# One more Toeplitz slot, used ahead by the last group, and a prologue in another order

**Trace summary.** One profiled execution on the slowest core, in us unless ns is written; L12 is line 12 of the kernel. 1 busy time (PEld: TensorE's weight loads), 2 busy tenths in 40 slices (PEclk: granted clock), 3 DMA queues, 4 the chain that ended last, 5 costly groups with the idle time before them and its releaser, 6 DMA issues.

```text
span 661.0 us, 15356 instructions
## 1 busy us (share of the span) xinstructions
PE 535.7 (81%) x6162; PEld 402.8 (61%) x6162; DVE 524.6 (79%) x1217; ACT 400.9 (61%) x661; POOL 169.0 (26%) x234
## 2 busy tenths in 40 slices
PE   3002388777885657999999999999999999999993
PEld 2001276666675424677767777777777777776673
DVE  4989999999993476778888888888888888888443
ACT  2764375666631346766766766767766766767542
POOL 1899443232000022112212211302302212112000
PEclk9555779788896669999999999999999999999997
DMA  7900414454554623303313323222232223100001
GB/s 225 338 2 0 121 39 111 124 131 130 132 147 114 208 95 95 96 1 96 130 40 97 92 77 97 68 101 96 64 103 97 63 99 101 40 5 30 33 33 63
DMA packets 71922, 61.76 MB, mean 93 GB/s; under 512 B 1904, under 2 KB 69680, under 8 KB 71856
## 3 DMA queue, kind: packets, MB, share of 16 engines
q1 hardware_dynamic: 71856, 60.83, 30.5%
HBM read 52.17 MB, written 8.65 MB: 92 GB/s over the span
## 4 chain that ended last, share of the span: by engine, by line
PE 58%; DVE 5%; ACT 2%; POOL 1%; issue 1%; ACTq 0%; POOLq 0%
PE ps_f L1047 25%; PE ps_a L1030 23%; PE ps_z L1009 7%; PE ps_yT L998 2%; PE ps_hT L1019 2%; POOL rstd_c L874 1%; DVE xres L1145 1%; DVE w L1168 1%; DVE stats_c L1149 1%; DVE zproj L1111 1%; DVE yT L1107 0%; ACT hin L908 0%; DVE a L1164 0%; ACT a L925 0%; ACT a L928 0%
## 5 line engine op out<-in xcount | busy, mean ns | idle before, releaser
L1030 PE MATMUL ps_a<-hT,w 128*128 128x512 f16 x768 | 188.3, 382 | 3.8 <-ACT a L928 2.3
L1047 PE MATMUL ps_f<-w,a 128*128 128x256 f16 x1536 | 187.3, 273 | 0.0
L1047 PEld LDWEIGHTS ps_f<-w,a 128*128 128x128 f16 x1536 | 151.3, 98 | 28.3
L925 ACT ACTIVATE a<-ps_a,b_now 128x512 f16<-128x512 f32 x128 | 87.9, 687 | 119.7 <-PE ps_a L1030 119.3
L874 POOL TENSOR_TENSOR rstd_c<-var,minus_half_c 128x4 f32<-128x4 f32 x48 | 63.8, 1330 | 349.2 <-DVE var L1103 349.2
L1164 DVE TENSOR_TENSOR a<-a 128x512 f16<-128x512 f32 x128 | 87.0, 688 | 76.2 <-ACT a L928 75.8
L1030 PEld LDWEIGHTS ps_a<-hT,w 128*128 128x128 f16 x768 | 75.4, 99 | 70.2 <-ACT a L928 2.7
L928 ACT ACTIVATE a<-ps_a,b_now 128x512 f32<-128x512 f32 x128 | 87.2, 681 | 0.7 <-DVE a L1164 0.7
L399 PE MATMUL psT<-constants,tab 128*128 128x128 f32 x96 | 22.0, 370 | 55.1 <-DVE tab L550 40.2
L1009 PE MATMUL ps_z<-wp,yT 128*128 128x256 f16 x384 | 50.6, 285 | 8.8 <-DVE yT L1107 4.7
L399 PEld LDWEIGHTS psT<-constants,tab 128*128 128x128 f32 x96 | 14.2, 184 | 59.6 <-DVE tab L550 40.7
(11 more groups left out here) (170 smaller groups left out, 845.4 us busy)
## 6 DMA issues: line engine op xcount, KB each, us to landing
big<-kpad SPq DMA_DIRECT2D x8, 2048.0 KB, 10.2
w_raw<-in_L_ffn_w_dram SPq DMA_DIRECT2D x16, 1024.0 KB, 5.3
big<-in_L_attn_x_dram SPq DMA_DIRECT2D x8, 1024.0 KB, 11.6
xin<-in_L_attn_x_dram SPq DMA_DIRECT2D x16, 512.0 KB, 5.2
out_dram<-ff SPq DMA_DIRECT2D x16, 512.0 KB, 2.9
b<-in_L_ffn_b_dram SPq DMA_DIRECT2D x8, 128.0 KB, 4.7
kpad<-ksb SPq DMA_DIRECT2D x32, 4.0 KB
local<-in_const_dram SPq DMA_DIRECT2D x1, 290.0 KB, 3.2
```

The source lines that it names most:

```text
L925: act.activation(a16[:, k % 2, 0, f], ps_a[:, f % A_BANKS], ACT.Gelu_apprx_tanh, scale=1.0 / W_SCALE, bias=b)
L1030: last = pe.matmul(ps_a[:, f % A_BANKS], w1[:, k // 2, wk, h, f * P:(f + 1) * P], hT[:, k % 2, xk, h].rearrange("p t n -> p (t n)"), start ...
L1047: last = pe.matmul(ps_f[:, r, t], a16[:, k % 2, ak, f, tokens], w2[:, k // 2, wk, f], start=(t == 0 and f == 0 and n == 0), stop=(t == 1 a ...
```

**Timings so far.**

- time, median of 3 runs: 662.18 us (661.07 to 663.33)
- the profiled execution: its time, its span: 662.78 us, 661.0 us
- mean granted TensorE clock: 0.91
- busy: PE, VectorE (DVE), ScalarE (ACT), GpSimd (POOL): 535.7, 524.6, 400.9, 169.0 us
- DVE busy from 17 to 50 us, and from 50 to 82 us: 30.09 of 33, 30.60 of 32 us
- DVE busy from 98.5 to 115 us (a steady group): 15.81 of 16.5 us
- PE and DVE busy from 197.1 to 217.3 us: 10.84 and 6.09 of 20.2 us
- Toeplitz loads (big<-kpad): 8 of 2048 KB, median 10.2 us to landing

**Task.**

```python
# x: (8, 1024, 256); dt, A, C: one state space of 32 complex states per channel
K = 2.0 * einsum('dn,dnl->dl', C * (exp(dtA) - 1) / A, exp(dtA[:, :, None] * t)).real
y = irfft(rfft(layernorm(x), 2L) * rfft(K, 2L))[:L]     # a causal convolution over 1024 steps
x = x + layernorm(gelu(y) @ W.T + b)
tokens = layernorm(x).reshape(8 experts, 1024 tokens, 256)
h = gelu_tanh(tokens @ w1 + b1)                          # 256 -> 1024
x = x + layernorm(h @ w2 + b2)                           # 1024 -> 256
```

**Patch.** A second Toeplitz slot is laid over the parameters' temporaries (`temps`); groups take the two slots in turn, but the load for group g still waits for the products of group g - 1, except in the last group, whose load waits for those of group 5. In the last group the kernel values come before the transposes, their high half comes straight behind the Gelu, and the low half inside the recurrence of the group before. In the prologue the ten carry steps on VectorE stand behind the first scaling, the statistics of the last two sequences have a variance each, GpSimd makes all kernel weights in one pass and normalises no tile of the last chunk, ScalarE normalises these 8 tiles between the first group's evacuations, and two more tiles of sequence 5. The split of W on ScalarE and VectorE stands further back, and the first group's kernel values stand behind its states. `step`, `rprod` and `ksb` lie in a part of `big` that x leaves.

```diff
     ROUNDS = GQ // 2
-    SEGMENTS = (slice(0, 1), slice(1, 2), slice(2, 4), slice(4, 6), slice(6, 8))
-    SEGMENT_OF = (0, 1, 2, 2, 3, 3, 4, 4)
-    ACT_PARTS, POOL_PARTS, DVE_PARTS = 6, 3, 1
+    SEGMENTS = (slice(0, 1), slice(1, 2), slice(2, 4), slice(4, 6), slice(6, 7), slice(7, 8))
+    SEGMENT_OF = (0, 1, 2, 2, 3, 3, 4, 5)
+    ACT_PARTS, POOL_PARTS, DVE_PARTS = 7, 3, 1
...
+        spare = big[:, 7 * row:8 * row]
+        rprod = spare[:, 0:4 * GQ * B].rearrange("p (k q e b) -> p k q e b", k=2, q=GQ, e=2)
+        step = spare[:, 256:256 + 4 * Q].rearrange("p (k q e) -> p k q e", k=2, e=2)
+        ksb = spare[:, 512:512 + P].bitcast(F16).rearrange("p (t k) -> p t k", k=2)
+        toeps = [at.bitcast(F16).rearrange("p (d i k) -> p d i k", d=GC, k=2)
+                 for at in (big[:, 2 * row:4 * row], temps[:, 0:2 * row])]
...
-                if g > 0:
+                if g == G - 1:
+                    sp.wait_ge(toep_used, g - 1)
+                elif g >= 1:
                     sp.wait_ge(toep_used, g)
-                else:
-                    sp.wait_ge(norm_act, ACT_PARTS)
-                    sp.wait_ge(norm_pool, POOL_PARTS + B)
+                if g == 1:
+                    sp.wait_ge(late_done, CARRIES_AT)
+                    sp.wait_ge(out_of_w, 2)
+                if g == 0:
+                    sp.wait_ge(norm_act, ACT_PARTS + B)
+                    sp.wait_ge(norm_pool, POOL_PARTS)
                     sp.wait_ge(norm_dve, DVE_PARTS)
 
                 src = bass.AP(io["kpad"].tensor, g * (GC * 4 * P), [[2, P], [4 * P, GC], [1, 2 * P]])
-                sp.dma_start(toep.rearrange("s d i k -> s d (i k)"), src).then_inc(toep_in, 16)
+                sp.dma_start(toeps[g % 2].rearrange("s d i k -> s d (i k)"), src).then_inc(toep_in[g % 2], 16)
...
-            def kernel_weights(g):
-                if g == 0:
-                    pool.wait_ge(late_done, WEIGHTS_AT)
-                if g >= 2:
-                    pool.wait_ge(k_done, g - 1)
+            def kernel_weights():
+
+                pool.wait_ge(late_done, WEIGHTS_AT)
                 for k in range(2):
                     for half in range(2):
-                        tt(weights[:, g % 2, k, half::2, half * J:half * J + J],
-                           mask.unsqueeze(1).broadcast_to([P, HQ, J]),
-                           cw[:, k, g * GQ + half:(g + 1) * GQ:2].unsqueeze(2).broadcast_to([P, HQ, J]),
-                           ALU.mult).then_inc(w_ready, 1)
+                        tt(weights[:, k, half::2, half * J:half * J + J],
+                           mask.unsqueeze(1).broadcast_to([P, Q // 2, J]),
+                           cw[:, k, half:Q:2].unsqueeze(2).broadcast_to([P, Q // 2, J]), ALU.mult).then_inc(w_ready, 1)
...
+            reciprocal_root(0)
             pool.wait_ge(decay_ready, 2)
...
             assert steps[0] == LATE, steps[0]
-            reciprocal_root(0)
             reciprocal_root(1)
             magnitudes(0)
             reciprocal_root(2)
             normalise([(3, c) for c in range(3)])
             reciprocal_root(3)
+            reciprocal_root(4)
             normalise([(3, c) for c in range(3, C - 1)])
-            reciprocal_root(4)
-            normalise([(5, c) for c in SOON])
-            for b in range(B):
-                normalise([(b, C - 1)])
-            kernel_weights(0)
-            magnitudes(1)
-            kernel_weights(1)
-            for g in range(2, G):
+            reciprocal_root(5)
+            normalise([(5, c) for c in range(2, C - 1)])
+            kernel_weights()
+            for g in range(1, G):
                 magnitudes(g)
-                kernel_weights(g)
...
             act.activation(sn, w[:, 11], ACT.Sin)
             act.activation(hs, w[:, 11], ACT.Sin, scale=0.5).then_inc(centre_ready, 1)
@@ -360,28 +377,35 @@
             act.activation(pairs[:, 2, 1], w[:, 8], ACT.Sin, scale=-TWO_PI)
             act.wait_ge(centre_angle, 2)
             act.activation(pairs[:, 2, 0], w[:, 18], ACT.Sin, scale=-TWO_PI, bias=half_pi[:]).then_inc(centre_ready, 1)
+            normalise(0, SOON)
             trigonometry(0)
-            act.wait_ge(w_turned, 1)
+            for b in (1, 2, 4, 6):
+                normalise(b, SOON)
+            normalise(5, range(2))
+            normalise(7, range(4, C - 1))
+            for i in range(ROUNDS):
+                evacuate(0, i)
+                for b in (2 * i, 2 * i + 1):
+                    normalise(b, (C - 1,))
+            upper_x(0)
+            upper_k(0)
+            trigonometry(1)
             act.activation(sh["wp"][:, 0], ps_w, ACT.Copy, scale=W_SCALE).then_inc(w_hi, 1)
             act.activation(sh["bias"][:], ps_bias, ACT.Copy)
             act.activation(sh["b1"][:], ps_b1, ACT.Copy).then_inc(out_of_w, 1)
-            for b in (0, 1, 2, 4, 6):
-                normalise(b, SOON)
-            normalise(7, range(4, C - 1))
-            for g in range(-1, G + 1):
+            trigonometry(2)
+            for g in range(G + 1):
                 if there(g - 1):
                     gelu(g - 1)
-                for i in range(ROUNDS):
-                    if there(g + 1):
+                if g + 1 == G - 1:
+                    upper_k(g + 1)
+                if there(g + 1):
+                    for i in range(ROUNDS):
                         evacuate(g + 1, i)
-                    if there(g + 1) and i == 0:
-                        upper_k(g + 1)
-                if there(g + 1):
+                        if i == 0 and g + 1 < G - 1:
+                            upper_k(g + 1)
                     upper_x(g + 1)
-                if g == -1:
-                    trigonometry(1)
-                    trigonometry(2)
-                if g >= 0 and there(g + 3):
+                if there(g + 3):
                     trigonometry(g + 3)
                 if there(g):
                     act.activation(warm[:, g + 1:g + 2], warm[:, 0:1], ACT.Gelu)
...
                     pe.wait_ge(psk_zeroed, 1)
-                pe.wait_ge(w_ready, 4 * g + 4)
+                    pe.wait_ge(w_ready, 4)
+                pe.wait_ge(tab_done, 2 * g + 2)
                 if g >= 1:
                     pe.wait_ge(k_lo, g)
                 for half in range(2):
                     for k in range(2):
                         for u in range(HQ):
                             q = 2 * u + half
...
             last.then_inc(w_turned, 1)
-            for g in range(-1, G):
+            def turned_states(g):
+                turn(g, 0)
+                for i in range(ROUNDS):
+                    if i == 0 and 1 <= g < G - 1:
+                        kernel_values(g)
+                    if i < ROUNDS - 1:
+                        turn(g, i + 1)
+                    states(g, i)
+
+            turned_states(0)
+            kernel_values(0)
+            for g in range(G):
                 if there(g + 1):
-                    turn(g + 1, 0)
-                    kernel_values(g + 1)
-                    for i in range(ROUNDS):
-                        if i < ROUNDS - 1:
-                            turn(g + 1, i + 1)
-                        states(g + 1, i)
-                if there(g):
-                    within(g)
-                    between(g)
+                    if g + 1 == G - 1:
+                        kernel_values(g + 1)
+                    turned_states(g + 1)
...
 
-            def recurrence(g):
+            def recurrence(g, chunks):
 
                 n = REC_STEPS * g
                 zg = z[:, g % 2]
-                dve.wait_ge(scale_step, SCALE_STEPS * g + SCALE_STEPS)
+                if 1 in chunks:
+                    dve.wait_ge(scale_step, SCALE_STEPS * g + SCALE_STEPS)
                 if g == 0:
                     dve.wait_ge(late_done, CARRIES_AT)
                 by = step[:, :, group(g)].rearrange("p k q e -> p k (q e)").unsqueeze(3).broadcast_to([P, 2, 2 * GQ, B])
-                for c in range(1, C - 1):
+                for c in chunks:
                     if n + c > 1:
                         dve.wait_ge(rec_step, n + 3 * c - 3)
                     before = zg[:, c - 1].rearrange("p q k b -> p (q k) b")
-                    tt(rprod[:].rearrange("p k q e b -> p k (q e) b"),
+                    tt(rprod.rearrange("p k q e b -> p k (q e) b"),
                        before.unsqueeze(1).broadcast_to([P, 2, 2 * GQ, B]), by, ALU.mult).then_inc(rec_step, 1)
                     for e in range(2):
...
             dve.wait_ge(const_in, 32)
-            phases(0)
             statistics(0)
             variance(0)
+            phases(0)
             statistics(1)
             variance(1)
             dve.wait_ge(late, 6)
             dve.reciprocal(w[:, 5], w[:, 9]).then_inc(inverse_done, 1)
-            for r in range(1, B // 2):
+            for r in (1, 2):
                 statistics(2 * r)
                 statistics(2 * r + 1)
                 variance(r + 1)
+            for b in (6, 7):
```

(100 more changed lines are left out.)

1 line of the change is left out of this document (removed).

**Predicted.** The vector engine was taken to set the mixer's pace up to the last recurrence, then the last group's unoverlapped wait for its Toeplitz matrices. 662.2 - 6.5 (mixer's end) - 4.5 (prologue) = 651.2, rounded to 651 us, range 646 to 656.

**After the run.** New time over old: 0.9876, so faster.

| | before | after |
|---|---|---|
| time, median | 662.75 us (6 runs, 661.07 to 663.71) | 654.89 us (6 runs, 653.11 to 657.45) |
| ratio | | 0.9876 (95% interval 0.9854 to 0.9897) |
| profiled execution: its time, its span | 662.78, 661.0 us | 653.44, 651.7 us |
| first recurrence starts | 81.94 | 77.55 |
| the last group's recurrence starts | 197.14 | 192.99 |

So the kernel is faster by 7.9 us, 1.2%. Between the two traces the span falls by 9.3 us: 4.4 up to the first recurrence, 0.2 given back in the steady groups, 3.7 from the last recurrence to the feed-forward stage (20.2 to 16.5), 1.5 in that stage.

A forecast was written before the change was run, and what follows sets the result against it.

The forecast's parts named there:

- The prologue, 4.5 us: Before the first recurrence: only idle time and slow operations can give; first recurrence near 77.5 instead of 81.94, about 4.5 us.
- less GpSimd work beside VectorE: Prologue: GpSimd's 11.5 us of normalising, during which vector operations run longer, falls to about a third.
- a wait of 2.52 us: Prologue: the vector engine's 2.52 us wait for the last tile's mean is filled with the late parameter steps.
- The end of the mixer, 6.5 us: Last group: Toeplitz load lands near 200.5, the recurrence sets the end, last products start about 204.3 instead of 211.12; 6.5 us gained.
- The feed-forward stage keeps its pace: Feed-forward stage, after the mixer: no change in its time was expected; the steady groups likewise.
- The way to the other side: ScalarE's longer queue and W copies delay the first group some 9 us, colder TensorE clock eats the rest: 665 us; slower 0.03.

**Why the prediction was right about the direction and too large in size.**

The forecast was 651 us, in a range of 646 to 656, as 662.2 less 6.5 at the mixer's end and 4.5 in the prologue. Measured were 654.89 us, 7.9 less than before. The time lies in the range, but partly by luck: the feed-forward stage took 1.5 us less, where the forecast had no change. Without that the time would be about 656.4 us, just outside the range, by an estimate from these two numbers.

**The main cause of the gain** has two halves. The first is VectorE's path to the first recurrence, 4.4 us shorter (81.94 to 77.55); somewhat over half of that is shown to be interference with GpSimd. With the eight tiles of the last chunk put back on GpSimd alone, the stretch before the first recurrence grew by 2.4 us, VectorE's busy time in it from 29.9 to 32.9 us with the same instructions, and the kernel took 657.75 us. The second is the earlier load of the last group's Toeplitz matrices: from the last recurrence to the feed-forward stage it takes 16.5 us in place of 20.2. Given to the old prologue alone, it started the feed-forward stage 3.3 us earlier, and the kernel took 660.87 us where 662.31 was measured beside it. By the ratios that part alone brings 0.3%, of the 1.2% of the whole change; the other 0.9%, about 6 us, goes with the new prologue, in whose traces the feed-forward stage is shorter too. The new prologue with the old end was not measured.

**The prologue, 4.5 us: right in size, with one step in part wrong.** The forecast named less GpSimd work beside VectorE and a wait of 2.52 us that would be filled, and put the first recurrence at 77.5; it was at 77.55. GpSimd's tiles fell to 4.0 us in place of 11.5, about a third, as forecast. The wait was filled only in part: with six parameter steps ahead of it, VectorE still waited 1.66 us. Of the 4.5 us of that stretch, 2.4 are the eight tiles, and 0.4 are the carry steps' place, by the trace of a run with the carry steps alone in front of the first scaling. Some 1.7 us are left for the rest (the wait, two more tiles on ScalarE, the weights in one pass); the idle time, 3.9 before and 3.0 after, is part of it, and none of these was tried alone. The Trainium skill, "SBUF — State Buffer", section "Who interferes with whom", says that a VectorE instruction with two inputs in SBUF contends with a GpSimd instruction that reads SBUF. The trace agrees: five two-input steps of 64 elements in that stretch took 0.36 us on the mean before, and 0.24 after, when GpSimd is done with its tiles earlier. Steps with one input grew as well: two of 64 elements took 1.2 us together before, 0.5 after, and 1.3 with the eight tiles put back.

**The end of the mixer, 6.5 us: the step that failed.** It measured 3.7 us. The forecast read: "The load then starts near 190 and lands ... near 200.5. Then the recurrence sets the end." With the last group's part alone on the old prologue, the conditions of that sentence, the low half was ready at 188.7 as forecast (188), but the load started at 193.0 and its products at 203.6, and the last products began at 207.8, not 204.3. The forecast gave the four 4 KB stores of the low half two microseconds. They are issued while the load of group 6 is still running, and came through only behind it: the last load started 10.6 us behind that of group 6, both there and in the changed kernel, where a full load takes 10.2 us. A second slot removed the wait for a buffer and left the transfers one behind the other. Stores from another engine's queue did not change this (4.7 us from the low half to the load, with one queue 4.5), and none of their packets moved while that load ran at its full rate. With half of the last load left out, TensorE did not wait for it and the feed-forward stage started at 206.36 in place of 209.47. So by the traces the late landing cost the missing 3 us, though the medians of these two kernels (653.76 and 654.89 us) do not tell them apart.

The sum had two slips of its own there. From 211.12 to 204.3 it is 6.8 us, where 6.5 were counted. And it left out the 96 products between the landing and the last products: they took 4.66 us before, so from a landing at 200.5 they would have been over at about 205.2, behind the 204.3 that the recurrence was to set.

**The clock, which the sum left out.** The granted clock goes from full (2.4 GHz) to half at 196.3, just where TensorE begins to idle 1.9 us for the load, and the 96 products within the chunks take 5.2 us; at full clock group 6's took 3.0. With twelve transposes of the identity in that gap the clock stayed up until 199.9, and the products took 4.3 us. What makes it fall at its moment is open. It is not this gap alone: with the half load the gap was only 0.45 us, and the clock fell before it began, at 195.3; the products then took 4.1 us. Nor were the transposes needed for the clock to outlast TensorE's work: with the carry steps alone put back in front it stayed full through 2.6 us of idle time. In that run, and in the one with the transposes, TensorE had not paused in group 6's last products; in the changed kernel and with the half load it had.

**"The feed-forward stage keeps its pace": wrong by 1.5 us, in favour.** It took 443.7 us before, 442.2 after, and 444.3 with the last group's part alone; in six traces with the new prologue, whole or but for one part, it took 441.9 to 442.7 us. The granted clock in its first 20 us does not explain it alone: 0.67 before, 0.83 after, but 0.66 in the run with the carry steps in front, which took 442.7 us. What does was not tried.

**The way to the other side did not come.** It had ScalarE's ten more tiles and the later split of W hold up the first group's states and products. VectorE's only wait in that stretch is the 1.66 us for GpSimd. Nor was the clock lower at the start of the feed-forward stage.

What stays open: the traces differ by 9.3 us and the medians by 7.9. The profiled execution of the changed kernel is near the low end of its own runs (653.44 in 653.11 to 657.45), and so are most of those of the six kernels of the experiments, while the runs of the kernel before stay within 3 us (661.07 to 663.71). No trace was taken of a longer execution, so where its 1 to 4 us more go is not known; the trace is the better witness for single stretches here, the medians for the sum.

**What to carry to other kernels.**

A second buffer lets a load start early, but not while the load before it is still running: put the two transfers on one time axis, and add the small stores that the second one depends on, for here they came through only behind the first, before counting on its landing. Then add what runs between the landing and the next step, at the clock of the trace's own rows.

Where VectorE sets the pace and GpSimd works beside it, add up VectorE's instructions in both places: moving work from GpSimd to an engine with room (here 8 tiles to ScalarE) can pay in VectorE's own instruction lengths. Look first at which instructions meet. In the steady groups the GpSimd work that went, the weights' products of 16 elements, had met VectorE's steps without lengthening them (0.42 to 0.43 us beside them and elsewhere), and its going paid nothing. What stayed was the magnitudes, whose last product has 512 elements and takes 1.07 us: beside it one VectorE step of 224 elements took 1.23 us in place of 0.39 in most groups, in both kernels. To move that product was not tried.

**What the runs showed of the hardware.**

- Four 4 KB stores issued during a 2 MB load took 4.3 to 5.5 us from the data to the start of the load that waits for them (seven traces), and 2.3 us with no load running. The waiting load started 10.6 to 11.2 us behind the one before it. Another issuing queue made no difference (4.7 us), and none of its packets moved in the 1.6 us between its first issue and the end of the load's flow.
- VectorE steps took longer while GpSimd worked: one-input steps of 64 elements up to 1.06 us in place of 0.20, a two-input step of 256 elements 1.22 in place of 0.42, one of 512 elements 1.58 in place of 0.68, each 0.8 to 0.9 us more. The tables of 1,024 elements stayed at 1.21 to 1.22 us beside GpSimd's tiles; a step of 2,048 elements took 2.70 us in place of 2.28 beside the magnitudes.
- The granted clock fell to half within 0.1 us of TensorE's going idle in the changed kernel (196.22, 196.3), 0.4 us ahead of it with the half load (195.69, 195.3), 0.5 us behind it in the kernel before (199.55, 200.05) and 2.6 us behind it with the carry steps in front (196.27, 198.85). In the first two TensorE had paused once before, 1.35 and 0.25 us between products with 56 columns, in the last two it had not paused in those products.
